# State-space layer on eight cores: where ScalarE takes its slice of the weight sums within a step

### What does this kernel compute?

```python
def _L0_attn_ref(x, A_log, D, W_xproj):          # N = 16 states per channel
    x_proj = jnp.einsum('bld,ed->ble', x, W_xproj)
    dt = jax.nn.softplus(x_proj[..., :Dm])
    B_ssm = x_proj[..., Dm:Dm + N]
    C_ssm = x_proj[..., Dm + N:]
    A = -jnp.exp(A_log)
    def step(h, inp):
        x_t, dt_t, B_t, C_t = inp
        h = jnp.exp(dt_t[..., None] * A) * h + dt_t[..., None] * B_t[:, None, :] * x_t[..., None]
        return (h, jnp.einsum('bdn,bn->bd', h, C_t) + D * x_t)
    ...
def _weight_quant(w):
    scale = jnp.clip(jnp.mean(jnp.abs(w)), EPS_W)
    return jnp.clip(jnp.round(w / scale), -1, 1) * scale
def _bitlinear(x, w, b):
    xq = _activation_quant(_layer_norm(x))
    return jnp.einsum('bsd,fd->bsf', xq, _weight_quant(w)) + b

x = x + _layernorm(_L0_attn_ref(_layernorm(x), A_log, D, W_xproj))
x = x + _layernorm(_bitlinear(gelu(_bitlinear(_layernorm(x), w1, b1)), w2, b2))
```

### What was edited?

The helper that takes a slice loses the sign pass of the rounding slices, which becomes a function of its own. In each step the first slice is now taken between the decays of the third group (`act_decay(e, k, 2, n)`) and those of the fourth; the sign pass of a rounding slice stays where both passes were, ahead of the next step's second group. Where a step has two slices, the second is taken ahead of the next step's second group as before, except in step 1 of chunks 1 to 7, where it follows `act_dxx`. SyncE's order of loads is not touched.

```diff
         e.activation(out=ws[n % 2], in_=ws[n % 2], func=AF.Identity,
                      scale=winv[:, 0:1], bias=magp[:, 0:1]).then_inc(s_wv, 1)
+
+    def act_slice_sign(e, n):
+        _, _, i = slices[n]
         e.wait_ge(s_wv, i + 1)
         if i >= 1:
             e.wait_ge(s_wst, 16 * i)
@@
             if dh == 9 and c + 1 < NCH:
                 x_rstd(c + 1, 1)
+            todo = list(range(first_of[k], first_of[k + 1]))
+            if todo:
+                act_slice(e, todo[0])
             for n in range(4):
                 act_decay(e, k, 3, n)
             if k == 0:
@@
             if k >= 1:
                 act_y(e, k - 1)
             act_dxx(e, k)
+            if dh == 1 and c >= 1 and len(todo) > 1:
+                act_slice(e, todo[1])
             if dh in (3, 4) and c >= 1:
                 r_squares(c - 1, dh - 3)
@@
             if dh in (5, 6) and c >= 1:
                 r_round(c - 1, dh - 5)
-            for n in range(first_of[k], first_of[k + 1]):
-                act_slice(e, n)
+            if todo and slices[todo[0]][0] == "round":
+                act_slice_sign(e, todo[0])
+            if not (dh == 1 and c >= 1) and len(todo) > 1:
+                act_slice(e, todo[1])
+                if slices[todo[1]][0] == "round":
+                    act_slice_sign(e, todo[1])
             if k + 1 < NK:
                 for n in range(4):
                     act_decay(e, k + 1, 1, n)
```

### What did one profiled run look like?

One profiled execution on the slowest core, in us unless ns is written; L12 is line 12 of the kernel. 1 busy time (PEld: TensorE's weight loads), 2 busy tenths in 40 slices (PEclk: granted clock), 3 DMA queues, 4 the chain that ended last, 5 costly groups with the idle time before them and its releaser, 6 DMA issues.

```text
span 3829.1 us, 58209 instructions; the slowest of 8 cores (3814.9 to 3829.1 us)
## 1 busy us (share of the span) xinstructions
PE 3420.5 (89%) x17412; PEld 2259.7 (59%) x17412; DVE 2818.8 (74%) x3217; ACT 2177.5 (57%) x4062; POOL 1951.5 (51%) x1577
## 2 busy tenths in 40 slices
PE   6888888888878778888769999999997999999998
PEld 5777777777777677777664444444443444444443
DVE  4978999999998799999997777777775433433432
ACT  5878778788787787888875777777530000000000
POOL 4878989989898798998980222222210000000000
PEclk9787899989999899899989999999998999999999
DMA  6767575465654654656446887889647756655651
GB/s 207 234 196 227 167 220 171 162 220 176 211 175 151 220 169 176 210 165 231 154 176 219 258 259 261 277 278 289 226 142 216 184 136 164 159 144 151 160 160 50
DMA packets 336055, 741.78 MB, mean 194 GB/s; under 512 B 187264, under 2 KB 196096, under 8 KB 291200
## 3 DMA queue, kind: packets, MB, share of 16 engines
q1 hardware_dynamic: 314448, 645.52, 55.2%
q0 software_dynamic: 20912, 92.28, 7.3%
q10 hardware_dynamic: 384, 0.26, 0.0%
HBM read 577.28 MB, written 118.75 MB: 182 GB/s over the span
## 4 chain that ended last, share of the span: by engine, by line
PE 54%; DVE 21%; issue 10%; ACT 8%; DMA 3%; POOL 2%; DVEq 1%; ACTq 0%; SPq 0%; POOLq 0%
PE pb L1519 23%; PE pb L1500 22%; DVE pb L1068 11%; PE pb L1426 5%; DVE hcb L1084 5%; ACT pb L723 4%; DVE hcb L1068 2%; PE pb L1442 2%; PE pb L1408 2%; POOL ub L1292 1%; ACT wsl L654 1%; DMA wsl<-w1t 1%; DMA xq2t<-xq 1%; DVE bnst L999 1%; DVE dtb L1052 1%
## 5 line engine op out<-in xcount | busy, mean ns | idle before, releaser
L1292 POOL TENSOR_TENSOR ub<-dxt,bbf 128x1024 f32<-128x1024 f32 x512 | 1203.9, 2362 | 60.9 <-DMA bbf<-bc_s 38.3
L1426 PE MATMUL pb<-xlt,wxt 128*128 128x256 f32 x4096 | 978.5, 397 | 88.5 <-DVE dtb L1052 87.2
L1068 DVE TENSOR_TENSOR_SCAN pb<-pb,ub 128x1024 f32<-128x1024 f32 x384 | 880.3, 2292 | 111.4 <-ACT pb L723 81.9
L723 ACT ACTIVATE pb<-dtb,appT 128x255 f32<-128x255 f32 x2048 | 846.7, 460 | 203.0 <-DVE pb L1068 116.4
L1426 PEld LDWEIGHTS pb<-xlt,wxt 128*128 128x128 f32 x4096 | 799.4, 199 | 218.5 <-issue 107.8
L1500 PE MATMUL pb<-w1s,xq1t 128*128 128x512 fp8e4 x4096 | 892.9, 381 | 20.8 <-DVE hb L1198 20.8
L1519 PE MATMUL pb<-w2s,xq2t 128*128 128x512 fp8e4 x4096 | 884.2, 379 | 0.0
L1442 PE MATMUL pb<-identT,hcb 128*128 128x128 f32 x4096 | 580.6, 305 | 264.1 <-DVE hcb L1084 229.0
L1442 PEld LDWEIGHTS pb<-identT,hcb 128*128 128x128 f32 x4096 | 541.3, 160 | 306.8 <-issue 304.6
L1500 PEld LDWEIGHTS pb<-w1s,xq1t 128*128 128x128 bf16 x4096 | 402.1, 98 | 511.2 <-issue 33.8
L1519 PEld LDWEIGHTS pb<-w2s,xq2t 128*128 128x128 bf16 x4096 | 400.8, 98 | 483.3
(11 more groups left out here) (104 smaller groups left out, 2669.6 us busy)
## 6 DMA issues: line engine op xcount, KB each, us to landing
wxt<-wxpt SPq DMA_DIRECT2D x128, 1024.0 KB, 9.2
wsl<-w1t SPq DMA_DIRECT2D x72, 1024.0 KB, 7.4
wsl<-w2t SPq DMA_DIRECT2D x64, 1024.0 KB, 6.7
gp<-w2t SPq DMA_DIRECT2D x128, 512.0 KB, 5.8
g_s<-gb SPq DMA_DIRECT2D x256, 256.0 KB, 3.7
gp<-g_s SPq DMA_DIRECT2D x128, 512.0 KB, 4.9
w1r<-w1t POOLq DMA_DIRECT2D x112, 512.0 KB, 5.8
tok<-x SPq DMA_DIRECT2D x32, 1024.0 KB, 10.4
```

Source lines behind the costliest of these rows:

```text
L723: e.activation(out=a_ps[g % 2][:, n * TC + 1:(n + 1) * TC], in_=dtb[k % 3][:, 1:TC], func=AF.Exp, scale=app[:, dh * NST + s:dh * NST + s + ...
L1068: e.tensor_tensor_scan(out=out, data0=a_ps[g % 2], data1=ub[:, u:u + 4 * TC], initial=0.0, op0=ALU.mult, op1=ALU.add).then_inc(s_sc, 1)
L1292: e.tensor_mul(ub[:, at_:at_ + 4 * TC].rearrange("p (n t) -> p n t", n=4), dxt[k % 2].unsqueeze(1).to_broadcast([128, 4, TC]), bbf[:, j * ...
L1426: mm = e.matmul(x_ps, wxt[k % 2][:, dc * 128:(dc + 1) * 128], xlt[c % 2][:, dc * TC:(dc + 1) * TC], start=(dc == 0), stop=(dc == ND - 1))
```

### How fast was the old version?

| | before |
|---|---|
| median of the runs | 3835.09 us (3832.68 to 4034.2) |
| profiled execution | 3830.64 us, span 3829.1 us |
| VectorE busy | 2818.8 us (74% of the span) |
| ScalarE busy | 2177.5 us (57%) |
| GpSimd busy | 1951.5 us (51%) |
| TensorE busy | 3420.5 us (89%) |
| scans (L1068) | 512, 2292 and 2280 ns each |
| sums' slices (L654) | 128, 1898 ns each |
| decays (L723) | 2048, 460 ns each |
| last slice begins at | 2002.6 us |

### Faster or slower?

Slower: a run takes 0.56% more time than it did.

The changed kernel took 3859.09 us (median of 7 runs, 3846.29 at the lowest) against 3835.09 us before: ratio 1.0056, 95% interval 1.0039 to 1.0073. It is slower by about 21 us by the ratio, and the forecast was 10 us faster. A few executions of each kernel ran some per cent longer with one die at a lower clock (4107.77 us, for one); the medians include them, the ratios do not. The profiled execution took 3846.29 us, span 3844.8 us.

A forecast was written before the change was run, and what follows sets the result against it. VectorE's scans were taken to set the pace, ScalarE costing time only where decays come late (86.6 us). Sum: 3835 - 50 (shorter waits) + 38 (late loads) + 2 (later norm) is about 3825 us, range 3795 to 3858.

The forecast's parts named there:

- the late load at the chunk starts: First slice's load at seven chunk starts, issued behind the broadcast loads: the moved slice waits for it, stopping VectorE, 38 us.
- the predicted stop: Fourth scan at a chunk start: its decays, behind the late slice, end at 52.4 against 47.0, stopping VectorE about 5.5 us.
- its worst case: Chunk starts: loads land later still, GpSimd and y sums held too, 10 us at each of seven, gain only 30: 3875 us.
- its 0 to 5 us for side effects: Two steps that normalise the next tokens: the norm comes 2 us later, 0 to 5 us over the kernel.
- about 25 of 40 stops: State-space part, where VectorE's scans idle 86.6 us for decays in 40 places: perhaps 25 gain close to 2 us each.
- 50 us off: VectorE's waits for late decays in the state-space part: the moved slice shortens them, some 50 us off in all.
- 40 us on: Added time: 38 us of stops at seven chunk starts, plus 2 us for the later norm.

### Why was the prediction wrong?

**The main cause.** The changed kernel is slower because in the first step of chunks 1 to 7 ScalarE now waits for the slice's load with the copy of y behind it, and VectorE's statistics of y stop for that copy: 46.5 us in seven places. The move everywhere but there took 0.9941 of the kernel before, the move there alone 1.012, and the product of the two, 1.0060, is close to the measured 1.0056. With the load issued ahead of the C rows' broadcasts instead of behind them the changed kernel took 0.9932.

**Where the cost arises: right. Its path: wrong.** The prediction saw the late load at the chunk starts and priced it by the fourth scan, whose decays stand behind the slice: 5.5 us each, 38 us in all. But ahead of the fourth scan of that step VectorE's program has its statistics of y, which need ScalarE's y copy. That copy also stands behind the slice, and it is wanted earlier than the decays: in chunk 4 the statistics began at 1054.50 us, the moment the copy was done, and the scan at 1057.52. The price was 46.5 us in the trace and 46 us by the run with those seven slices moved alone. With the copy put ahead of the slice, the predicted stop appeared, at 22.8 us in all, and the kernel took 0.9945. The prediction named the y sums only in its worst case, and there as an extra. That its 38 us came near the 46.5 is luck: the wait that it summed up is worth 22.8, as its 5.5 us, read in chunk 4 (4.7 measured there), shrank to about 1 us in each of the last three chunks.

**The ordinary steps.** The same copy held the statistics elsewhere too, 0.6 to 1.1 us at a time in nine places, 7 us in all. The prediction had no term for this; its 0 to 5 us for side effects were for the norm of the next chunk's tokens.

**The gain: right in kind, twice too large.** The prediction let about 25 of 40 stops shrink by nearly the whole pass, 50 us. But 19 of the 40 stops were shorter than the pass of 1.90 us, so no more than 21 could give that much. The scans' waits for decays fell from 86.6 to 52.6 us, 34 us, some 7 of which went again in the waits for the copy, and the run without the chunk starts gained 23 us (17 us among cores granted a clock of 0.950 or more). This was the larger miss of the sum. Where the B/C product of the next chunk is evicted, the stop shrank only from 2.16 to 1.83 us: the delayed y copy delayed TensorE's transposes, the product behind them and the eviction, by 1.56 of the 1.9 us. In the first step of chunk 5 the sign pass of a rounding slice waited 9.80 us for the store of the slice before, which SyncE issues behind the same broadcasts, and the scan's stop stayed (10.74 us before, 11.75 after). Taking work off a stop helps only down to the next thing that the engine waits for.

**The sum.** Forecast: 50 us off, 40 us on. Measured by the halves: 23 us off, 46 us on. Both misses point the same way, and 3859.09 us lies 1 us beyond the range of 3795 to 3858.

**Why the load is late.** Mostly because it is issued late. In the changed kernel the buffer for the first slice of chunk 4 was free at about 1031.9 us, but SyncE issued the load at 1040.15: from 1031.91 on it was in the four C-row broadcasts ahead of it. Issuing one of them took 0.32 us; the rest was waiting, as each overwrites C rows that the last step's products still read. Over the seven chunk starts the issue came about 6 to 8.5 us after the buffer was free, and 14 in chunk 5, where the stores of two rounded slices also stand ahead. Issued ahead of the broadcasts, the load went out as soon as the buffer was free, and the slice waited for it in two chunk starts alone, 1.6 and 0.3 us.

The way from issue to landing is long in either place: in chunk 4, 10.3 us behind the broadcasts and 9.4 ahead of them, where the median of the second weight's loads is 6.3. The page "DMA: Bandwidth & Descriptors" of the Trainium skill says, under "Queues, rings and completion order", that each DMA engine consumes a queue's descriptors in ring order. By that rule a load issued behind broadcasts also starts behind them on the engines; the traces leave it 0.9 us of the delay in chunk 4 and at most 1.4 at any chunk start, against the 8 us by which the issue itself was late.

**What stays open.** A second set of runs of the changed kernel gave 1.0013 (0.9985 to 1.0042), with the same waits for the copy (66.2 us). Among cores granted a clock of 0.950 or more the changed kernel took 16 us longer than the kernel before in that set and 20 us in the first; the ratio is lower because the kernel before was granted 0.929 there on average and the changed kernel 0.943. Why their clocks differed is not shown.

### What carries over to other kernels?

When work moves forward in an engine's program, list everything that now stands behind it, not just the instruction it was placed ahead of: for each, ask who waits for it and when. Here the small copy of 0.36 us mattered more than the four decays of 1.65 us (46.5 us of stops against 22.8). A piece of work that waits for a transfer takes that transfer's delay to all that is behind it, so moving it forward needs its load moved forward too, and the load can go forward only if its buffer comes free earlier: both edits together gave 0.9932, the one alone 1.0056 and the other alone 1.0031.

### What did the runs show that I had not expected?

In the executions that the ratios count, the kernel before took 3833.5, 3849.2 and 3852.8 us (medians of the three sets of runs), a spread of 0.5%, as large as the effect studied. Its cores that were granted a clock of 0.950 or more took 3820.9, 3817.1 and 3819.9 us on average: at like clocks the three sets agree within 4 us. Even a ratio to runs of the same set carried an error here, as the two kernels of one set were granted different clocks (0.929 and 0.943). An effect near half a per cent should be read from cores at like granted clocks, too.
